# First norm, recurrent block, last norm and gate in one staggered stage, with wide reciprocals and early tables

### What does this kernel compute?

```python
h = embed_and_four_layers(x)                      # (32, 256, 128)
z = (h - mean(h)) / sqrt(var(h) + 1e-5)           # plain layer norm, x1 in the kernel
r = z
u = layernorm(z) * ln_w + ln_b                    # norm of the norm: x2, then X
xg, v = split(u @ W_in.T)                         # 64 + 64 features
v = conv1d(v, conv_w, 5 taps) + conv_b
Be = v @ (exp(gamma_log)[:, None] * (B_re + 1j * B_im)).T
states = scan over time: s = Lam * s + Be         # Lam complex, by nu_log and theta_log
y = (states @ (C_re + 1j * C_im).T).real
h = h + (gelu(xg) * y) @ W_out.T + b_out + r
X = (h - mean(h)) / sqrt(var(h) + 1e-5)           # last norm
logits = X @ gate_w + gate_b                      # the gate of 8 experts, top 2 of them
h = h + experts(X, logits)
```

### Which lines change?

The three stages become one, tail_stage, of 16 + 5 steps written out without a loop. In step i the first norm treats pair i, the input projection and the convolution pair i-1, the scan pair i-2, the output pair i-3, the last norm pair i-4, the gate pair i-5. The variance is now formed by a matmul of the squares with a 128x128 matrix of 1/128, so it stands in every partition; square root and reciprocal then run on 128x512, and the result is multiplied with the centred values in PSUM. Each product has one PSUM bank instead of two. The gate's logits come from matmuls with X as the stationary operand, without a transpose. ScalarE runs Gelu and Sqrt in the same step. The tables move, with the loads of the recurrent weights, into the embedding stage: their instructions are the same, and stand on VectorE ahead of the sums into hT.

```diff
@@ embed_stage
             sp.dma_start(pos_rows[:, :, :], pos[0:SEQ, :].rearrange("(t p) d -> p t d", p=P)).then_inc(pos_in, DMA)
-            if beside:
-                beside(sp)
+            beside(sp)
+            tables.load(sp)
+
+        @block.scalar
+        def _(act):
+            tables.tables_on_scalar(act)
...
             dve.tensor_copy(posT[:, :], pos_ps[:, 0:SEQ]).then_inc(setup_copied, 1)
+            tables.tables_on_vector(dve)
             dve.wait_ge(setup_copied, 2)
             with dve.Fori(0, pairs) as i:
...
+    def tables_on_scalar(self, act):
+        tiny, nu, theta, gamma, exped, sined = self.tiny, self.nu, self.theta, self.gamma, self.exped, self.sined
+        act.wait_ge(self.loaded, self.loads * DMA)
...
+    def tables_on_vector(self, dve):
...
+        dve.wait_ge(self.exped, 4)
...
+def tail_stage(nc, hT, X, ident, weights, logits, eps, beside=None):
...
+            for i in range(STEPS):
+                f = i - 2
+                if has(f):
+                    gp.wait_ge(Bv_made, 3 * f + 3)
...
+                    gp.tensor_tensor(drive_s[f % 2][:, :], Bv_turned[f % 2][:, :], sin_flat, ALU.mult)\
+                      .then_inc(sin_made, 1)
+                    gp.wait_ge(scanned, f + 1)
...
+                    gp.tensor_tensor(state_s[f % 2][:, :], state[f % 2][:, :], sin_flat, ALU.mult)\
+                      .then_inc(state_s_made, 1)
+                if has(i):
+                    gp.wait_ge(x1_made, i + 1)
+                    h = columns(hT, i * PAIR, PAIR)
+                    gp.tensor_tensor(h, h, x1[:, :], ALU.add).then_inc(h_added, 1)
...
+            for i in range(STEPS):
+                a, b, d, e = i - 3, i - 4, i - 1, i - 5
...
+                    pe.matmul(y_ps[0:N, :], C_cos[:, :], state_c[a % 2][:, :], start=True, stop=False)
+                    pe.matmul(y_ps[0:N, :], C_sin[:, :], state_s[a % 2][:, :], start=False, stop=True)\
+                      .then_inc(y_made, 1)
...
+                    pe.matmul(centre2_ps[:, :], centre[:, :], columns(hT, b * PAIR, PAIR),
+                              start=True, stop=True).then_inc(centred2, 1)
...
+                if has(i):
+                    if i >= 1:
+                        pe.wait_ge(x1_made, i)
+                    pe.matmul(centre1_ps[:, :], centre[:, :], columns(hT, i * PAIR, PAIR),
+                              start=True, stop=True).then_inc(centred1, 1)
...
+                    pe.matmul(in_ps[:, :], w_inT[:, :], columns(X, d * PAIR, PAIR),
+                              start=True, stop=True).then_inc(projected, 1)
...
+                    pe.matmul(o_ps[:, :], w_outT[:, :], product[a % 2][:, :], start=True, stop=True)\
+                      .then_inc(o_made, 1)
...
+                    pe.matmul(varied2_ps[:, :], mean[:, :], squared2[:, :], start=True, stop=True)\
+                      .then_inc(variances2, 1)
...
+                    pe.matmul(varied1_ps[:, :], mean[:, :], squared1[:, :], start=True, stop=True)\
+                      .then_inc(variances1, 1)
...
+                    for t in range(3):
+                        last = pe.matmul(B_ps[:, :], taps[t][:, :], v_pad[d % 2][:, :, 2 * t:2 * t + SEQ],
+                                         start=(t == 0), stop=(t == 2))
...
+                    for t in range(T):
+                        last = pe.matmul(varied2_ps[:, t * E:(t + 1) * E], columns(X, e * PAIR + t * P, P),
+                                         weights.gate[:, :], start=True, stop=True)
...
+            for i in range(STEPS):
+                b, d, f = i - 4, i - 1, i - 2
...
+                    act.activation(squared1[:, :], centre1_ps[:, :], ACT.Square).then_inc(squares1, 1)
...
+                    act.activation(gated[d % 4][:, :], in_ps[0:N, :], ACT.Gelu).then_inc(gelued, 1)
...
+                    act.activation(root2[:, :], varied2_ps[:, :], ACT.Sqrt, bias=eps_of[0][:, :]).then_inc(roots2, 1)
...
+                    for n in (1, 0):
+                        act.activation(root1[n][:, :], varied1_ps[:, :], ACT.Sqrt, bias=eps_of[n][:, :],
+                                       scale=1.0 + n * eps).then_inc(roots1, 1)
...
+            for i in range(STEPS):
+                a, b, d, f, e = i - 3, i - 4, i - 1, i - 2, i - 6
...
+                    dve.tensor_tensor(drive_c[:, :], Bv[f % 2][:, :], cos_flat, ALU.mult).then_inc(cos_made, 1)
...
+                    dve.tensor_tensor(product[a % 2][0:N, :], y_ps[0:N, :], gated[a % 4][:, :], ALU.mult)\
+                       .then_inc(product_made, 1)
...
+                    dve.wait_ge(sin_made, f + 1)
+                    dve.tensor_tensor(drive[:, :], drive_c[:, :], drive_s[f % 2][:, :], ALU.add).then_inc(drive_made, 1)
...
+                    dve.tensor_tensor_scan(state[f % 2][:, :], decay_flat, drive[:, :], 0.0, ALU.mult, ALU.add)\
+                       .then_inc(scanned, 1)
...
+                    dve.tensor_copy(v_pad[d % 2][0:N, :, BEFORE:BEFORE + SEQ], v).then_inc(v_low, 1)
+                    dve.tensor_copy(v_pad[d % 2][N:P, :, BEFORE - 1:BEFORE - 1 + SEQ], v).then_inc(v_high, 1)
...
+                    dve.tensor_tensor(state_c[f % 2][:, :], state[f % 2][:, :], cos_flat, ALU.mult)\
+                       .then_inc(state_c_made, 1)
...
+                    dve.scalar_tensor_tensor(out=h, in0=o_ps[:, :], scalar=out_bias[:, 0:1], in1=h,
+                                             op0=ALU.add, op1=ALU.add).then_inc(h_made, 1)
+                if has(b):
+                    dve.wait_ge(roots2, b + 1)
+                    dve.reciprocal(inverse2[:, :], root2[:, :]).then_inc(inverses2, 1)
+                    dve.wait_ge(inverses2, b + 1)
+                    dve.tensor_tensor(columns(X, b * PAIR, PAIR), centre2_ps[:, :], inverse2[:, :], ALU.mult)\
+                       .then_inc(X2_made, 1)
+                if has(i):
+                    for n, m in enumerate((1, 0)):
+                        dve.wait_ge(roots1, 2 * i + n + 1)
+                        dve.reciprocal(inverse1[m][:, :], root1[m][:, :]).then_inc(inverses1, 1)
...
+                    dve.tensor_tensor(x2[:, :], centre1_ps[:, :], inverse1[1][:, :], ALU.mult).then_inc(x2_made, 1)
...
+                    dve.tensor_tensor(x1[:, :], centre1_ps[:, :], inverse1[0][:, :], ALU.mult).then_inc(x1_made, 1)
```

More of the change, by code:

```diff
@@ L998, in _ @@
                 take_piece(("f", f), f, drain_base, 1, g)
[L1003 to L1023, removed]
@@ L1269, in __init__ @@
         self.nu, self.theta, self.gamma = (pool.sbuf(name, [P, 1]) for name in ("nu", "theta", "gamma"))
-        self.loaded = pool.sem("loaded")
-        self.loads = 17
+        self.norm_w = pool.sbuf("norm_w", [P, 1])
+        self.norm_b = pool.sbuf("norm_b", [P, 1])
+        self.gate = pool.sbuf("gate", [P, E])
+        self.gate_row = pool.sbuf("gate_row", [P, E])
+        self.tiny = [pool.sbuf(f"tiny{t}", [P, 1]) for t in range(8)]
+        self.turns_i = pool.sbuf("turns_i", [P, 1], I32)
+        self.cos = pool.sbuf("cos", [P, 2, SEQ])
+        self.sin = pool.sbuf("sin", [P, 2, SEQ])
+        self.part = [pool.sbuf(f"part{t}", [P, SEQ]) for t in range(2)]
+        self.decay = pool.sbuf("decay", [P, 2, SEQ])
+        self.loaded = pool.sem("loaded")
+        self.gate_row_zeroed = pool.sem("gate_row_zeroed")
+        self.exped = pool.sem("exped")
+        self.angles = pool.sem("angles")
+        self.sined = pool.sem("sined")
+        self.chain = pool.sem("chain")
+        self.loads = 21
     def load(self, sp):
@@ new lines, in tables_on_vector, with chained @@
+    def tables_on_vector(self, dve):
+        tiny, theta, cos, sin, decay, part = self.tiny, self.theta, self.cos, self.sin, self.decay, self.part
+        TWO_PI_HI = 6.28125
+        TWO_PI_LO = 0.0019353071795864769
+        count = [0]
+        def chained(instruction):
+            count[0] += 1
+            instruction.then_inc(self.chain, 1)
+            dve.wait_ge(self.chain, count[0])
+        dve.wait_ge(self.exped, 4)
+        chained(dve.tensor_scalar(self.B[:, :], self.B[:, :], self.gamma[:, 0:1], None, ALU.mult))
+        chained(dve.tensor_scalar(tiny[3][:, :], theta[:, :], 1.0 / (TWO_PI_HI + TWO_PI_LO), None, ALU.mult))
+        chained(dve.tensor_copy(self.turns_i[:, :], tiny[3][:, :]))
+        chained(dve.tensor_copy(tiny[3][:, :], self.turns_i[:, :]))
+        chained(dve.tensor_scalar(tiny[4][:, :], tiny[3][:, :], TWO_PI_HI, None, ALU.mult))
+        chained(dve.tensor_tensor(theta[:, :], theta[:, :], tiny[4][:, :], ALU.subtract))
+        chained(dve.tensor_scalar(tiny[4][:, :], tiny[3][:, :], TWO_PI_LO, None, ALU.mult))
+        dve.tensor_tensor(theta[:, :], theta[:, :], tiny[4][:, :], ALU.subtract).then_inc(self.angles, 1)
+        dve.wait_ge(self.sined, 2)
+        half_sin, quarter_sin, half_cos, c_step, s_step, spare = (tiny[t] for t in (1, 2, 3, 4, 5, 6))
+        chained(dve.tensor_tensor(spare[:, :], quarter_sin[:, :], quarter_sin[:, :], ALU.mult))
```

(193 more changed lines are left out.)

495 lines of the change are left out of this document (110 added, 385 removed).

### What does the profiler show before the change?

How to read it: one execution, slowest core, us unless ns; L and a number is a source line. 1 busy time by engine, 2 the same in 40 slices (tenths; PEclk the granted TensorE clock), 3 DMA queues, 4 the chain that set the end, 5 groups by cost and what they waited for, 6 DMA issues and landing times. The chain is left out here.

```text
span 3256.0 us, 71727 instructions
## 1 busy us (share of the span) xinstructions
PE 2998.5 (92%) x19816; PEld 2287.2 (70%) x19816; DVE 2235.6 (69%) x7381; ACT 2022.4 (62%) x6255; POOL 1723.6 (53%) x2842
## 2 busy tenths in 40 slices
PE   5888898999999999999999999999997578799999
PEld 4666666777777777777777777777774223599998
DVE  5777777788777777877777887787775565533333
ACT  4666666777766776776776777777774332344443
POOL 5776777766666666666666666676672231000000
PEclk9999999999999999999999999999999799899999
DMA  2000000000000000000000000000000000000000
GB/s 55 8 7 7 7 6 6 3 1 21 1 1 1 1 1 2 21 1 1 1 1 1 1 2 1 0 0 0 0 1 4 0 0 26 4 9 8 10 10 13
DMA packets 23039, 19.51 MB, mean 6 GB/s; under 512 B 3768, under 2 KB 19760, under 8 KB 22832
## 3 DMA queue, kind: packets, MB, share of 16 engines
q1 hardware_dynamic: 20784, 13.10, 1.4%
q0 software_dynamic: 2048, 4.20, 0.8%
HBM read 13.09 MB, written 4.19 MB: 5 GB/s over the span
## 5 line engine op out<-in xcount | busy, mean ns | idle before, releaser
L461 POOL TENSOR_SCALAR lay_probs<-lay_probs,lay_inverse 128x256 f32<-128x256 f32 (+1 forms) x2048 | 893.2, 457 | 729.2 <-DVE lay_inverse L729 716.2
L915 ACT ACTIVATE lay_probs<-lay_probs,lay_least 128x256 f32<-128x256 f32 (+1 forms) x2048 | 903.7, 442 | 503.8 <-DVE lay_least L720 502.7
L720 DVE CUSTOM_DVE_ANT_0 lay_probs<-lay_ps_unit,lay_mask 128x256 f32<-128x256 f32 (+1 forms) x2048 | 590.8, 353 | 102.0 <-PE lay_ps_unit L527 59.7
L734 DVE COPY lay_probsT<-lay_ps_unit 128x512 f32<-128x512 f32 x512 | 350.6, 685 | 194.8 <-PE lay_ps_unit L552 193.2
L527 PEld LDWEIGHTS lay_ps_unit<-lay_K,lay_Q 64*128 64x128 f32 x4096 | 337.0, 187 | 146.3 <-issue 83.0
L527 PE MATMUL lay_ps_unit<-lay_K,lay_Q 64*128 64x256 f32 (+1 forms) x4096 | 411.4, 339 | 28.6 <-DVE lay_probsT L734 25.0
L915 ACT ACTIVATION_READ_ACCUMULATOR lay_probs<-lay_probs,lay_least 128x1 f32 x2048 | 382.6, 187 | 0.0
L451 POOL TENSOR_TENSOR lay_hidden_lo<-lay_hidden,lay_hidden_hi 128x512 fp32r<-128x512 f32 x256 | 324.3, 1287 | 32.2 <-ACT lay_hidden_hi L908 32.2
L1923 DVE SCALAR_TENSOR_TENSOR exp_total<-exp_ps_y,exp_route_now,exp_total 128x128 f32<-128x128 f32 x512 | 144.1, 344 | 272.0 <-PE exp_ps_y L1839 272.0
L427 POOL TENSOR_TENSOR lay_O_lo<-lay_O,lay_O_hi 128x512 fp32r<-128x512 f32 x256 | 330.4, 1290 | 0.7 <-ACT lay_O_hi L937 0.7
L1886 ACT ACTIVATE exp_hidden<-exp_ps_hidden,exp_b_col 128x512 f32<-128x512 f32 x256 | 176.1, 688 | 244.0 <-PE exp_ps_hidden L1829 244.0
(11 more groups left out here) (289 smaller groups left out, 6568.0 us busy)
## 6 DMA issues: line engine op xcount, KB each, us to landing
out<-exp_total SPq DMA_DIRECT2D x16, 256.0 KB, 2.3
first_raw<-in_L_tok_W SPq DMA_DIRECT2D x8, 256.0 KB, 5.1
first_raw_q<-in_L_tok_Wq SPq DMA_DIRECT2D x4, 256.0 KB, 2.7
first_raw_k<-in_L_tok_Wk SPq DMA_DIRECT2D x4, 256.0 KB, 2.9
first_raw_v<-in_L_tok_Wv SPq DMA_DIRECT2D x4, 256.0 KB, 3.8
first_raw_o<-in_L_tok_Wo SPq DMA_DIRECT2D x4, 256.0 KB, 4.5
all_expert_w<-in_L_ffn_w SPq DMA_DIRECT2D x1, 1024.0 KB, 5.5
all_expert_w<-in_L_ffn_w SPq DMA_DIRECT2D x8, 128.0 KB, 4.8
```

The lines of the kernel that those rows point to most:

```text
L461: gp.tensor_scalar(probs[k % 2][:, a:b], probs[k % 2][:, a:b], inverse[k % 2][:, q:q + 1], 1.0, ALU.mult, ALU.mult)\
L720: dve.tensor_tensor_reduce(out=probs[k % 2][:, a:b], in0=unit_ps[k % 2][h][:, own:own + width], in1=mask[:, 2 * P - width:2 * P], scale=SC ...
L734: dve.tensor_copy(probsT[k % 2][:, 0:4 * P], unit_ps[k % 2][0][:, :]).then_inc(turned_out[0], 1)
L915: act.activation(own, own, ACT.Exp, bias=least[k % 2][:, q:q + 1], scale=-1.0, accum_out=sums[k % 2][:, q:q + 1]).then_inc(exped, 1)
```

### What were the times without the change?

| | us |
|---|---|
| time, median of 3 runs (lowest to highest) | 3259.35 (3258.82 to 3260.16) |
| the profiled execution's own time, and its span | 3257.87, 3256.0 |
| embedding: SyncE's last weight issue ends; last sum into hT ends; layers' first instruction | 7.4; 24.6; 24.9 |
| layers: last sum into hT ends | 2460.9 |
| first norm, first instruction to barrier | 2464.0 to 2547 |
| recurrent block | 2547 to 2719.8 |
| last norm with gate | 2720.1 to 2793.7 |
| routing and experts | 2794 to 3256 |
| busy over the span: TensorE, VectorE, ScalarE, GpSimd | 92%, 69%, 62%, 53% |

### What was predicted before the run?

VectorE and the path through it were taken to set the fused stage's time: 348 us against 330 (plus 18), tables plus 20, some microseconds for low-clock matmuls, about 3300 us in all; range 3268 to 3335 us.

### Did it help?

The kernel now needs 0.62% more time.

The kernel after the change takes 3280.04 us (median; 3277.94 to 3281.57), beside 3259.69 us (3258.82 to 3260.16) for the kernel before on the same chip: ratio 1.0062, 95% interval 1.0045 to 1.0080, 20.35 us slower. The prediction said 3300 us, in a range of 3268 to 3335.

A forecast was written before the change was run, and what follows sets the result against it.

The forecast's parts named there:

- the layers it left out: Layers between embedding and fused stage: the forecast's sum has no term for a change in their time.
- The fused stage, predicted 348 us: Fused stage: full steps 240 us, first four about 15 each, drain 40, preparation 8; 348 against 330 before.
- The step that carried the forecast: VectorE in the fused stage: 6.25 ns a column makes a 512-column reciprocal about 3.35 us, three 10.1 us a step.
- The strongest case against it: Fused stage: wide reciprocal costs 0.7 us, full step 12.5, stage some 226, kernel near 3180 us; chance of faster 0.07.
- A full step: Fused stage: VectorE's work of 18.4 to 19 us plus a wait, counted as 20 us for each of twelve.
- waits for GpSimd: Full step: GpSimd adds x1 to hT before the drive's sine part, some 1.29 us each; VectorE waits about 1 us.
- The first four steps: Start of the fused stage: about 15 us each, with two reciprocals in the chain.
- the drain: Last five steps of the fused stage: about 40 us in all.
- the preparation: Ahead of the fused stage's steps: 8 us.
- The tables, predicted +20 us at the start: Embedding: tables wait for 21 loads, ready near 43 us; layers start near 45 us instead of 24.9.
- the 20.5 us saved further on: VectorE's table chain between the recurrent weights' arrival and the folding goes; this saving is already inside the 348 us.
- Matmuls at a low clock: Fused stage: matmuls slow after TensorE's idle stretch in each step, adding some microseconds.

### Why was the prediction nearly right: the reciprocals, and the layers it left out?

**Main cause.** The kernel became 20.35 us slower because each step of the fused stage puts three reciprocals of 128x512 on VectorE, which sets the stage's pace. They are 48 times 3.3 us, 158.4 us, where the two norms of before needed 5.9 us for theirs (16 of 203 ns and 16 of 169). With copies in place of the reciprocals, all else as after (so the inverse left out), the stage fell from 342.9 to 210.3 us and the kernel to 3148.0 us. The three old stages took 329.7 us, and some 311 us once the tables stood early: without the inverse the fused stage is some 100 us shorter than that, and the wide inverse takes more than all of it back. The kernel with the three old stages and the early tables ran at 3247.3 us: the fused stage by itself costs some 33 us, and the early tables by themselves gain 12, most of it in the layers.

**The fused stage, predicted 348 us, measured 342.9.** The step that carried the forecast, the price of a wide reciprocal by the slope between 8 and 64 columns, held: 3.35 us estimated, 3.32 to 3.34 measured. The strongest case against it, a reciprocal at the price of any wide operation, had 12.5 us a step and 3180 us (20 us less three times 2.65 would be 12.05); copies of 0.42 us gave 10.98 and 3148. A full step was put at 20 us and took 19.64, of which VectorE is busy for 17.6 (18.4 to 19 estimated) and waits for GpSimd for 1.86 (about 1 estimated; that GpSimd's sum into hT took 1.69 us and not 1.29 is about half of the difference). The first four steps were put at 60 us and took 58.5, the drain at 40 and took 41.7, the preparation at 8 and took 7.0.

**The tables, predicted +20 us at the start, measured +18.3.** The mechanism was right: they wait for the loads (last issue at 19.4 us) and hold back the sums into hT, so the layers start at 43.2 us and not at 24.9. In the forecast this loss and the 20.5 us saved further on nearly cancel, and so they did: with the tables moved back behind the layers, the embedding was 18.2 us shorter and the fused stage 18.3 us longer.

**Matmuls at a low clock, predicted "some microseconds", measured none on the path.** The slow matmuls are there: after TensorE's idle 6.49 us the next two take 2.07 us, and the same size 1.02 us later in the step; the granted clock is 0.81 over the full steps. But VectorE is busy or waits for GpSimd for 19.5 of the 19.64 us of a step, and GpSimd waits for VectorE's x1, so they lie beside the path; that is read from the step's rows, no run took the slow matmuls out alone. ScalarE's 33 table loads, 42 us, lie there too: with one load in place of 33 the step stayed at 19.64 us, the kernel at 3280.8.

**Where the sum failed: it took the layers as unchanged.** They ran 10.5 us faster, 2425.5 us instead of 2436.0. That is half of the distance between forecast and result; the rest is the fused stage (5 us less), the tables (2 us less) and the few microseconds for the clock. So the forecast doesn't owe its nearness to luck: without the layers' gain it would have been nearer. The cause is in the program of VectorE, not in the data or the start. A layers' start 16 us later, with nothing added to VectorE's program, left them at 2436.1 us. With 76 idle one-column fills added to VectorE ahead of them, and the start unmoved at 25.1 us, they took 2420.2, and the kernel 3245.4 instead of 3258.1. With the tables moved behind the layers they were back at 2437.1. What is shown, then, is that VectorE instructions put ahead of the layers' loops change the loops' time, and that pauses of VectorE that no other engine or transfer of data ends change their places with it.

What most of these pauses are, the trace shows. Before, after and with the fills, 15 of them last over 2 us, 38 to 39 us in sum; each stands behind a taken branch of VectorE at the end of a layer's loop, and in each of the 45 a packet of an instruction queue starts. They stand in the first, second and third layer before, and in the second, third and fourth after and with the fills. So the first layer ran 12.2 us faster after and the fourth 14.7 us slower; the second and third together ran 12.9 us faster, and there the pauses of up to 1.06 us that followed the long ones, 11 us in sum, are gone. The Trainium skill, page "Runtime: NRT & Kernel Launch", section "Instruction fetch mechanics", says that an engine's instructions come in blocks of 256, and that a taken branch to a target outside the two blocks at hand forces a fetch before the engine goes on. The trace agrees: in the loops of the layers the packets come in every pass or in none, and which loops have them changed when 76 instructions were put ahead. The page gives no length for such a stall; here it is 2.4 to 2.8 us. What takes the 1.5 to 1.9 us from the packet's landing to VectorE's next instruction, and what ends the shorter pauses, isn't shown. Nor is all of the gain with the fills: 12 of the 15.8 us, in the second and third layer, aren't in the pauses.

### What carries over to other kernels?

Where VectorE sets the pace, take an inverse where it is narrow and spread the result, not the other way round: spreading the variance first saves instructions and a matmul, but it turns 8 columns of reciprocal into 512, and the price went by the column. Read the slope from two widths in the profile; that between 8 and 64 columns predicted 512 within 1%. Before a change far from a long loop is credited or blamed for a gain of some tenths of a per cent, compare the loop's own time in both traces, since instructions added ahead of it can move it by that much, and look whether instruction packets come in its passes.

### What did the runs show of the hardware that was not expected?

- 76 idle VectorE instructions ahead of the layers' loops made the layers 15.8 us (0.6%) faster and the whole kernel 12.7 us.
- Behind the taken branch of a loop VectorE stood still for 2.4 to 2.8 us where an instruction packet was brought in at the branch; in the loops without such packets its next instruction came after 0.3 us.
- A copy of 128x512 from SBUF to SBUF took 0.42 us, a product of two such tensors 0.69 us, and a reciprocal 3.32 to 3.34 us: eight times the copy.
- GpSimd's sum into hT took 1.69 us on average, its product of the same size 1.26 to 1.30 us. The sum starts as VectorE does other work; whether that is what slows it wasn't tried.
- A table load of ScalarE took 1.283 us each time, and the next function began 0.02 us after it.
